# A stack of four graph layers on one core: separate buffers for two layers, one pool of PSUM tiles, another order of the steps

### Which function is being tuned?

```python
x = _layernorm(x + L0(x, adj))   # two rounds: exp(masked bilinear scores) * adj, row sums, times x @ W_lin, layer norm, relu
x = _layernorm(x + L1(x, adj))   # 12-head attention, head size 32, bias 2 * adj
x = _layernorm(x + L2(x, adj))   # two rounds: softmax(h @ h.T / sqrt(384)) * adj, upper, diagonal and lower part times
                                 # three projections of h, layer norm, relu
x = _layernorm(x + L3(x, adj))   # 12-head attention, bias adj
```

### What was edited?

L0 and L2 each get their own SBUF buffers for the transposed operands, masked scores, products and statistics, and semaphores of their own. Some buffers are merged in exchange: z of a layer lies in h_l, and L1's and L3's sum and output replace their input in place. The four PSUM tiles become one pool, in which every job has a fixed tile (PLACES); a job waits for the last reader (LAST_READ) of the tile's user before it, counted on one semaphore for VectorE's reads and one for ScalarE's. LAG is gone, since the dashes of WALK now count the whole distance in pairs. The whole WALK is rewritten; the lines with the steps C0.norm, T0, F.norm, Y.norm and I are shown. The arithmetic and the jobs are the same.

```diff
-LAG = {"L0": 0, "L1": 0, "L2": 1, "L3": 2}
+PLACES = {
+    0: "L1.S0 L1.S3 L0.H0 L1.P0 L3.K L3.S0 L3.X0 L2.hr0 L2.hs0 L3.X2 L3.P1 L2.hr1",
+    1: "L2.hl1 L2.C1 L0.mL0 L1.S2 L1.X3 L1.P1 L1.T L1.Y L3.S2 L2.I L2.S0 L3.S3 L1.I L1.Q L0.I L3.T",
+    2: "L2.hs1 L0.mR0 L0.U0 L3.I L3.Q L3.V L0.mL1 L0.U1 L3.X1 L2.X0 L2.C0 L1.K L1.V",
+    3: "L1.S1 L2.X1 L3.Y L1.X1 L1.X0 L0.C0 L1.X2 L0.T0 L0.mR1 L3.S1 L0.H1 L0.C1 L2.hl0 L3.P0 L3.X3 L2.T0 "
+       "L2.S1",
+}
+PLACE = {tuple(name.split(".")): n for n, names in PLACES.items() for name in names.split()}
+
+
...
 WALK = """
-    -L2:C0.norm -L2:T0 -L1:Q.lo -L2:T0.relu -L3:P1.out -L2:T0.hi -L1:K -L3:T -L1:K.hi -L2:T0.lo -L1:Q.stack_hi
...
-    -L2:F.shift -L2:F.norm L0:U0.exp L0:H0 L0:H0.out L0:U0.adj L3:load -L1:P0.out L3:I -L1:S3.add -L3:Y.shift
-    L3:I.hi -L1:S3.max L0:C0 -L1:xb L3:I.lo -L3:Y.norm -L1:X2 L0:C0.ctx -L1:X2.hi -L1:S3.exp L0:C0.stats L3:Q
-    L0:C0.root L3:Q.hi -L1:X2.lo -L1:X3 L0:C0.shift L0:C0.norm L0:T0 L3:Q.lo -L1:X3.hi L0:T0.relu L0:T0.hi L3:K
...
-    L3:V -L1:Y.res L3:S0 -L1:Y.stats L3:V.out L0:U1 -L1:Y.root -L1:Y.shift L3:S0.add -L1:Y.norm L3:V.hi
-    L3:S0.max -L1:store L0:U1.mask L3:S1 L0:H1 L3:S0.exp L0:U1.add L3:S1.add L2:I L0:U1.exp L3:S1.max L3:V.lo
...
-    L0:F.root L0:F.shift L0:F.norm L3:S3.add L2:S0.diag L2:X0.mask L2:hs0 L3:X2 L1:I L2:hr0.bias L2:C0 L3:S3.max
...
-    L3:X3.lo L3:P1 L2:C0.root L2:C0.shift
...
+    ---L2:F.stats ---L2:F.root --L2:load -L0:H0.out --L1:S2 --L1:X0.lo ---L2:F.shift -L0:U0.mask ---L2:F.norm
+    --L1:P0 -L0:U0.add ---L3:I -L0:U0.exp ---L3:I.hi --L1:S2.add --L1:P0.out ---L3:I.lo -L0:U0.adj --L1:X3
...
+    --L1:X2.hi -L0:C0.norm --L1:X2.lo ---L3:K ---L3:Q.hi -L0:T0 ---L3:K.hi ---L3:xb --L1:X3.lo --L1:P1 ---L3:Q.lo
...
+    --L1:Y.shift ---L3:S2.add ---L3:X0.hi --L1:Y.norm -L0:U1.add -L0:U1.exp ---L3:S2.max --L2:I ---L3:X1 -L0:H1.out
...
+    -L0:F.norm --L2:hl0.out ---L3:P0 --L2:hr0.bias ---L3:S3.add -L1:I --L2:X0.mask ---L3:S3.max --L2:C0
...
+    ---L3:X3.hi L0:load --L2:C0.norm -L1:K ---L3:X3.lo L0:I -L1:K.hi L0:I.hi -L1:K.lo -L1:Q.stack_lo --L2:T0
+    ---L3:P1 ---L3:P1.out -L1:V --L2:T0.relu L0:I.lo --L2:T0.hi -L1:Q.stack_hi --L3:load -L1:K.stack_hi --L2:T0.lo
...
 """
...
+class Tiles:
+
+
+    def __init__(self, full, read_by, tensors):
+        self.tensors = tensors
+        self.full = Signal(full, {kind: [(job, job, 1) for job in JOBS[kind]] for kind in JOBS})
+        self.read_by = {e: Signal(read_by[e], {kind: [(job, last[2:], 1) for job, last in LAST_READ[kind].items()
+                                                     if last[0] == e] for kind in JOBS}) for e in "VS"}
+        self.users = {n: sorted((WHERE[(k, j)][0], WHERE[(k, j)][1], k, j) for (k, j), p in PLACE.items() if p == n)
+                      for n in PLACES}
+
+    def tile(self, kind, job):
+        return self.tensors[PLACE[(kind, job)]]
+
+    def reader(self, kind, job):
+        return self.read_by[LAST_READ[kind][job][0]].sem
+
+    def user_before(self, kind, job, turn):
+
+        users = self.users[PLACE[(kind, job)]]
+        n = [(k, j) for _, _, k, j in users].index((kind, job))
+        for m in range(n - 1, n - 1 - (MOST_BACK + 2) * len(users), -1):
+            _, back, other, other_job = users[m % len(users)]
+            pair = turn.before(back - users[n][1] - m // len(users))
+            if turn.reg is not None or 0 <= pair.k < PAIRS:
+                return other, other_job, pair
+        return None
...
-        g_ht_hi = sb("g_ht_hi", [P, C, T], F16)
-        g_ht_lo = sb("g_ht_lo", [P, C, T], F16)
-        m_all = sb("m_all", [P, 4 * C * T], F16)
-        m_hi = [m_all[:, s * 2 * C * T:s * 2 * C * T + C * T].rearrange("p (c t) -> p c t", c=C) for s in range(2)]
-        m_lo = [m_all[:, s * 2 * C * T + C * T:(s + 1) * 2 * C * T].rearrange("p (c t) -> p c t", c=C)
-                for s in range(2)]
-
-        h_r = m_all[:, 0:2 * C * T].bitcast(F32).rearrange("p (g d) -> p g d", g=2)
-        h_s = m_all[:, 2 * C * T:4 * C * T].bitcast(F32).rearrange("p (g d) -> p g d", g=2)
-        h_l = sb("h_l", [P, 2, D + 1])
+        def gnn_tiles(kind):
+
+            tiles = {n: sb(f"{kind}_{n}", shape, dt) for n, shape, dt in (
+                ("ht_hi", [P, C, T], F16), ("ht_lo", [P, C, T], F16), ("h_l", [P, 2, D + 1], F32),
+                ("gated", [P, 2, 2, P], F32), ("exp_adj", [P, 2, P], F32), ("small", [P, 64], F32))}
+
+
+            return {**tiles, "z": tiles["h_l"][:, :, 0:D]}
+
+        G = {kind: gnn_tiles(kind) for kind in ("L0", "L2")}
+        ht = {kind: (G[kind]["ht_hi"], G[kind]["ht_lo"]) for kind in G}
+        logits = G["L0"]["gated"][:, 0]
+        G["L0"]["expu"] = logits
+        G["L2"]["expu"] = sb("expu", [P, 2, P])
         masks = sb("masks", [P, 2, 2, P])
-        gated = sb("gated", [P, 2, 2, P])
-        logits = sb("logits", [P, 2, P])
-        expu = sb("expu", [P, 2, P])
-        exp_adj = sb("exp_adj", [P, 2, P])
-        t32 = sb("t32", [P, C, T])
-        g_z = sb("g_z", [P, 2, D])
-        g_small = sb("g_small", [P, 64])
-
+        m_all = sb("m_all", [P, 4, C * T], F16)
+        m_hi, m_lo = ([m_all[:, 2 * s + n, :].rearrange("p (c t) -> p c t", c=C) for s in range(2)] for n in range(2))
+        h_r = sb("h_r", [P, 2, D])
+        h_s = sb("h_s", [P, 2, D])
+
+
+        G["L0"]["t32"] = m_all[:, 0:2, :].rearrange("p s f -> p (s f)").bitcast(F32).rearrange("p (c t) -> p c t", c=C)
+        G["L2"]["t32"] = h_s[:, :, :].rearrange("p g d -> p (g d)").rearrange("p (c t) -> p c t", c=C)
...
-        gnn = Slots(sem("gnn_full"), [sem("gnn_evac0"), sem("gnn_evac1")], psum[0:2], ("L0", "L2"))
-        att = Slots(sem("att_full"), [sem("att_evac0"), sem("att_evac1")], psum[2:4], ("L1", "L3"))
-        slots = {"L0": gnn, "L2": gnn, "L1": att, "L3": att}
+        ps = Tiles(sem("ps_full"), {"V": sem("ps_read_vector"), "S": sem("ps_read_scalar")}, psum)
...
-            def evacuated(kind, job, turn, *sources):
-
-
-
-                s = slots[kind]
-                other = [j for j in sources if s.evac(kind, j, turn) is not s.evac(kind, job, turn)]
-                if not other:
-                    return s.evac(kind, job, turn), s.free_at(kind, job, turn)
-                last = max(other, key=lambda j: s.number(kind, j, turn))
-                return s.evac(kind, last, turn), s.evac_at(kind, last, turn)
+            a_ht = (a_ht_hi, a_ht_lo)
+
+            def tile_free(kind, job, turn, *sources):
+
+
+                before = ps.user_before(kind, job, turn)
+                jobs = [before] * (before is not None) + [(kind, source, turn) for source in sources]
+                for e in "VS":
+                    counts = [ps.read_by[e].until(k, j, t) for k, j, t in jobs
+                              if LAST_READ[k][j][0] == e]
+                    if counts:
+                        pe.wait_ge(ps.read_by[e].sem, ps.read_by[e].value(max(counts), turn))
...
+                takers = {"L0": ("mL", "mR", "H"), "L2": ("S", "hl", "hr", "hs"), "L1": ("Q", "K", "V"),
+                          "L3": ("Q", "K", "V")}[kind]
+                if kind in G and base in takers:
+                    first = job == first_of(kind, *(taker + l for taker in takers))
+                else:
+                    first = base in takers and job == first_of(kind, *takers)
+                if first and l != "1":
+                    tile_free(kind, job, turn, "I")
+                elif base == "U":
+                    tile_free(kind, job, turn, "mL" + l, "mR" + l)
+                elif base == "C" and kind == "L0":
+                    tile_free(kind, job, turn, "H" + l)
+                elif base == "C":
+                    tile_free(kind, job, turn, "X" + l, "hl" + l)
+                elif base == "P":
+                    tile_free(kind, job, turn, f"X{2 * int(l)}", f"X{2 * int(l) + 1}")
+                elif job == "T":
+                    tile_free(kind, job, turn, "P0", "P1")
+                elif job == "Y":
+                    tile_free(kind, job, turn, "T")
+                else:
+                    tile_free(kind, job, turn)
...
```

More of the change, by code:

```diff
@@ new lines @@
+    ---L2:S1.max ---L2:S1.exp ---L2:hr1.out --L1:S1 ---L2:S1.delta ---L2:hs1 --L1:S1.add --L1:S1.max ---L2:X1
+    ---L2:hl1 ---L2:X1.mask --L1:S1.exp ---L2:hs1.out --L1:xb --L1:S0 ----L3:Y ---L2:hr1.bias ---L2:S1.diag
+    ---L2:hl1.out ---L2:C1 --L1:S0.add --L1:S0.max ----L3:Y.res ----L3:Y.stats ---L2:C1.ctx --L1:V.hi -L0:mR0
+    ----L3:Y.root ----L3:Y.shift ---L2:C1.stats ---L2:C1.center ---L2:C1.root --L1:X1 --L1:S3 --L1:S0.exp
+    -L0:mR0.hi ---L2:C1.apply --L1:X1.hi ----L3:Y.norm --L1:S3.add --L1:X1.lo -L0:mL0 -L0:mL0.hi --L1:S3.max
@@ L108 @@
 MOST_BACK = max(back for _, back, _ in ORDER)
+WHERE = {(kind, step): (n, back) for n, (kind, back, step) in enumerate(ORDER)}
 LOOP_TURNS = 2
-LOOP_START = 3 + MOST_BACK + (PAIRS - 3 - MOST_BACK) % LOOP_TURNS
-TURNS = PAIRS + 2 + MOST_BACK
+LOOP_START = 1 + MOST_BACK + (PAIRS - 1 - MOST_BACK) % LOOP_TURNS
```

(192 more changed lines are left out.)

355 lines of the change are left out of this document (171 added, 184 removed), and 8 rows, old and new, of the table LAST_READ.

### What does the profiler show before the change?

One profiled execution on the slowest core, in us unless ns is written; L12 is line 12 of the kernel. 1 busy time (PEld: TensorE's weight loads), 2 busy tenths in 40 slices (PEclk: granted clock), 3 DMA queues, 4 the chain that ended last, 5 costly groups with the idle time before them and its releaser, 6 DMA issues.

```text
span 3608.2 us, 73867 instructions
## 1 busy us (share of the span) xinstructions
PE 3098.3 (86%) x27392; PEld 2305.6 (64%) x27392; DVE 2593.7 (72%) x5398; ACT 1637.1 (45%) x3413; POOL 664.9 (18%) x654
## 2 busy tenths in 40 slices
PE   3589998998988989898998898899898898989964
PEld 2466666666666666666666666666666666666643
DVE  4368777777767867777876877777776886777763
ACT  3234445444445444444444544444444544444442
POOL 0122112211111211211211211211211221111110
PEclk7799999999999999999999999999999999999986
DMA  5011111111110111111111111111111111111110
GB/s 175 24 31 33 44 28 33 41 44 36 37 44 21 38 44 43 30 43 26 34 44 44 32 41 34 29 40 44 35 38 34 30 40 44 38 35 44 27 29 22
DMA packets 244259, 142.15 MB, mean 39 GB/s; under 512 B 29312, under 2 KB 243840, under 8 KB 243840
## 3 DMA queue, kind: packets, MB, share of 16 engines
q1 hardware_dynamic: 243840, 136.70, 14.6%
HBM read 48.50 MB, written 12.58 MB: 17 GB/s over the span
## 4 chain that ended last, share of the span: by engine, by line
issue 56%; PE 19%; POOL 10%; DVE 7%; SPq 3%; ACT 3%; DMA 1%; DVEq 1%; POOLq 0%; ACTq 0%
PE ps L503 15%; POOL g_small L1210 3%; SPq L475 2%; POOL x L1226 2%; PE ps L530 1%; POOL v_lo L1220 1%; POOL m_all L1214 1%; PE ps L618 1%; POOL masks L1189 1%; DVE g_small L967 1%; DMA stack_q<-weights_t 1%; POOL a_small L1210 1%; ACT g_z L722 1%; DVE sc L1080 1%; POOL logits L1196 1%
## 5 line engine op out<-in xcount | busy, mean ns | idle before, releaser
L503 PE MATMUL ps<-w_hi,g_ht_hi 128*128 128x384 f16 x1536 | 502.5, 327 | 22.0 <-DVE g_z L925 21.2
L799 ACT ACTIVATE sc<-sc,neg_max 128x128 f32<-128x128 f32 x1536 | 474.9, 391 | 69.4 <-DVE neg_max L1067 66.1
L503 PE MATMUL ps<-w_lo,g_ht_hi 128*128 128x384 f16 x1536 | 501.4, 326 | 0.0
L503 PE MATMUL ps<-w_hi,g_ht_lo 128*128 128x384 f16 x1536 | 501.3, 326 | 0.0
L503 PE MATMUL ps<-a_ht_lo,w_hi 128*128 128x256 f16 x1152 | 345.3, 300 | 17.1 <-issue 17.1
L503 PE MATMUL ps<-a_ht_hi,w_hi 128*128 128x256 f16 x1152 | 347.1, 301 | 5.8 <-DVE a_ht_lo L892 4.6
L503 PE MATMUL ps<-a_ht_hi,w_lo 128*128 128x256 f16 x1152 | 344.3, 299 | 0.0
L503 PE MATMUL ps<-g_ht_hi,w_hi 128*128 128x256 f16 x1152 | 316.2, 274 | 7.7 <-DVE g_ht_lo L899 5.7
L751 ACT ACTIVATE pt_hi<-ps 128x768 f16<-128x768 f32 x256 | 206.1, 805 | 249.1 <-PE ps L674 249.1
L503 PE MATMUL ps<-g_ht_lo,w_hi 128*128 128x256 f16 x1152 | 316.1, 274 | 0.0
L503 PE MATMUL ps<-g_ht_hi,w_lo 128*128 128x256 f16 x1152 | 316.1, 274 | 0.0
(11 more groups left out here) (147 smaller groups left out, 8018.1 us busy)
## 6 DMA issues: line engine op xcount, KB each, us to landing
stack_q<-qk_hi SPq DMA_DIRECT2D x512, 48.0 KB, 2.0
stack_k<-qk_hi SPq DMA_DIRECT2D x512, 48.0 KB, 2.0
adj<-adj SPq DMA_DIRECT2D x128, 128.0 KB, 2.3
x<-x SPq DMA_DIRECT2D x32, 384.0 KB, 4.3
stack_q<-qk_lo SPq DMA_DIRECT2D x256, 48.0 KB, 2.0
stack_k<-qk_lo SPq DMA_DIRECT2D x256, 48.0 KB, 2.0
out<-x SPq DMA_DIRECT2D x32, 384.0 KB, 4.7
adjt<-adj_t SPq DMA_DIRECT2D x32, 128.0 KB, 3.1
```

Source lines behind the costliest of these rows:

```text
L503: mm = pe.matmul(tile, a(k), b(k), start=(k == 0 and n == 0), stop=(k == C - 1 and n == 2))
L799: e = act.activation(sc[:, b % 2, h, :], sc[:, b % 2, h, :], ACT.Exp, bias=neg_max[:, b, h:h + 1])
```

### What were the times without the change?

| what | value |
|---|---|
| time, median of 3 runs | 3600.07 us (3593.81 to 3601.82) |
| span of the profiled execution | 3608.2 us |
| that execution's TensorE clock, mean granted | 0.943 |
| TensorE (PE) busy | 3098.3 us, 86% |
| VectorE (DVE) busy | 2593.7 us, 72% |
| ScalarE (ACT) busy | 1637.1 us, 45% |
| GpSimd (POOL) busy | 664.9 us, 18% |
| DMA, mean | 39 GB/s |

### Did it help?

Run time went up by 12.3%.

The changed kernel takes 4041.48 us against 3596.94 us (medians of four runs each), 1.1228 times as long (95% interval 1.1202 to 1.1254). It was forecast to be faster, and it is 444.5 us slower.

A forecast was written before the change was run, and what follows sets the result against it. TensorE was taken to set the pace, its idle time being what could be won; savings of 120, 40 and 30 us sum to 190, and 3600 less 190 gives 3410 us, 8 times in 10 between 3300 and 3520 us.

The forecast's parts named there:

- TensorE sets the pace, and what can be won is its idle time: Steady part, 500 to 3000 us: TensorE busy 2236.5 of 2500 us; the change can win the 263.5 us idle.
- 120 us off the transposes behind a normalisation in L0 and L2 (T0): Row transposes in L0 and L2 wait 136.4 us for the normalised g_z; 120 us of that was to go.
- 40 us off those of the layer inputs: Transposes of layer inputs wait 81.0 us for a normalised x; only half, 40 us, was to go.
- 30 us off two waits for low parts: Waits for m_all and pt_lo, 72.3 us: some 30 us back through separate L0 and L2 buffers and four shared tiles.
- 190 us come off: Whole kernel: the sum of the expected savings in TensorE's waits, 190 us off 3600 us.
- A projection of 27 matmuls covers T0 by 8 us: L3's K before L0's transposes, L1's before L2's: 27 matmuls of about 0.3 us, 8 us, cover a 2.2 us wait.
- Slower, because fixed tiles make TensorE wait for readers: Tiles reused two or three jobs apart: TensorE waits on VectorE's queue, 384 us lost, about 3790 us; slower had chance 0.10.

### Why was the prediction wrong?

**The main cause.** The kernel is slower because the new order comes to the first score job of each attention layer (the first product of Q and K in L1 and L3) too early. Between Q and that job SyncE has to issue 24 small copies, one after another, which put the high and low parts of Q and K into the two buffers that the score jobs read. In the layers that were traced this takes 16.2 to 18.8 us. The old order let 23.0 us pass on TensorE meanwhile in L3 and 19.5 us in L1, the new one 13.4 and 13.6 us. TensorE's wait for these copies rose from 27.8 to 575.4 us in total, 64 waits of 9 us. With 10 copies in place of 24 in the changed kernel (part of the score products left out, every matmul kept) that wait fell to 34.4 us and the time from 4041 to 3408 us. With the new buffers and semaphores kept and the old order and tiles put back the time was 3624 us.

**"TensorE sets the pace, and what can be won is its idle time": right, and half of the story.** Idle time can also be made. The prediction took the rows with long waits as the list of what a new order could change: 120 us off the transposes behind a normalisation in L0 and L2 (T0), 40 us off those of the layer inputs, 30 us off two waits for low parts. The copies' row stood at 27.8 us in the kernel before, since the old order hid the issuing. This is the step that failed: the sum had a term for long waits that were there, and none for a wait that was only just covered. More than that, part of what it booked as a gain was the cover. Of the 23.0 us in L3, TensorE spent 2.56 us waiting for T0's operand, and SyncE issued copies meanwhile.

**"190 us come off": with the copies nearly out of the way they did, but not all as idle time.** The rows that were priced shrank about as forecast in the changed kernel: T0's by 82 us (120 forecast), the inputs' by 46 (40), and the two for low parts by 50 (30). With the copies nearly out of the way the kernel ran at 3408 us, 190 us under the 3598 us of before. The profiled executions show what that is made of (us; the clock is the mean granted):

| | before | changed kernel | changed kernel, 10 copies |
|---|---|---|---|
| span | 3608.2 | 4039.5 | 3417.4 |
| TensorE busy, 27392 matmuls | 3098.3 | 3137.2 | 3018.9 |
| TensorE idle, waiting for the copies | 27.8 | 575.4 | 34.4 |
| TensorE idle otherwise | 482.1 | 326.9 | 364.1 |
| TensorE clock | 0.943 | 0.895 | 0.959 |

Idle time other than for the copies fell by 118 us with 10 copies (by 155 us with 24), short of the forecast 190, since new waits arose, such as that of L2's transposes for exp_adj with 64 us more. Another 79 us came from TensorE's busy time, which the prediction left alone. So the near agreement of the two 190 is luck.

**"A projection of 27 matmuls covers T0 by 8 us": wrong by a factor of almost three.** The 0.3 us of a matmul's row is its own length, and matmuls overlap. In the timeline of the changed kernel the matmuls of K's projection start 0.11 us apart, so 27 take 2.9 us, and 54.7 us of T0's wait stayed. The stretch from Q to the score job was not added up at all.

**"Slower, because fixed tiles make TensorE wait for readers": not what happened.** A loss had a price (3790 us), but from another cause, and the measured one is more than twice as large. With fewer copies and the same tiles the kernel is 5.2% faster than before (0.9478, interval 0.9435 to 0.9520).

**What the waits cost beyond their length.** After a wait of 8.8 us the 384-column matmuls started 0.32 us apart for over 5 us, at a granted clock of 0.50 (the 1.2 GHz level), where they had run 0.16 us apart at 1.00. The 10 copies shortened the span by 622 us: 541 us less waiting for copies and 118 us less busy time for the same matmuls, against 37 us more of other idle time. That the 118 us are these slow stretches fits the clock (0.959 for 0.895), but was not shown by itself.

**The repair by order alone is not free.** With the first score jobs moved behind 6 to 9 us of other work in the new order, the wait for the copies fell to 152.5 us, but the kernel still took 3842 us: 174 us came back as waits of the score transposes, the layer inputs and a projection. The new order is tight in several places at once.

**Issuing as a limit of its own.** In the layer L1 that was traced in the changed kernel, SyncE's track holds DMA issues for 18.3 of 18.8 us, while the DMA engines are 29% busy in that stretch (13% in the steady part). The Trainium skill, "Perfetto Trace Analysis", section "What 'DMA-bound' means", names the issuing engine's sequencer as a limit of its own, seen as a solid track of DMA slices. The trace agrees. In the kernel before, where the DMA engines are 14% to 15% busy, splitting 8 of the 24 copies in two, with the same bytes, made it 1.0602 times as long (1.0576 to 1.0629). The Trainium skill, "Perfetto Trace Analysis", section "DMA Optimizations", says that splitting DMAs may let a task end sooner if the DMA engines are generally idle. The measurement differs here: each half took as long to issue as a whole copy, 0.63 us.

### What carries over to other kernels?

Before you reorder, list the transfers that are issued in a row between a producer and its consumer, and compare the length of that row on the issuing queue with the time that passes on the consumer's engine meanwhile. Count only work as cover: a wait that the new order removes covers nothing any more. A wait near zero in the profile can be a deadline that is only just met. Take the time that a job holds TensorE from the starts in the timeline, not from the mean length of a matmul. A new order needs a price for every queue, the one that issues copies too.

### What was unexpected of the hardware?

- Issuing one of the copies that fill the buffers of the score jobs took SyncE 0.63 us at both sizes tried: 5.04 us for 8 copies of 16 partitions (24 KB each), 2.51 us for 4 of 32 (48 KB each). A 128 KB load of an adjacency matrix in the same queue took 0.45 us. So 24 copies of 48 KB cost over 15 us of issuing, while each lands 2.0 us (median) after its issue.
- A stretch of 8.8 us without matmuls was followed by over 5 us at the 1.2 GHz level (granted clock 0.50, with 1.00 before and after). In the kernel before, a wait of 2.6 us was followed by some 3 us in which K's matmuls started 0.21 us apart, and then 0.11 us (granted clock 0.58 from 1536.99 to 1540.93, 1.00 from 1541.1 to 1542.2).
